# Expert rows of a mixture-of-experts layer: loaded in 32-feature pieces and turned on VectorE instead of TensorE

## The edit

The rows of a slot are loaded by four transfers, each of 32 features into 32 partitions: partition p of piece i holds, for each group n of 32 rows, the 32 features 32i to 32i + 31 of row 32n + p. VectorE's transpose, which turns every 32 x 32 block in place, then gives features on partitions and rows along the free axis. TensorE no longer transposes slots. Gate and row index, 8 bytes a row, are loaded for all slots by two transfers of their own. All 16 slots of the ring are loaded in this way ahead of the seventh w1; after it each w1 load is followed by the load of a slot ten ahead, if there is one.

```diff
--- before.py
+++ after.py
@@ -40,7 +40,8 @@
 AHEAD = 16
 PADS = 4
 FILLS = -(-SLOTS // PADS)
-PARTS = [(0, 2), (2, 8), (8, AHEAD)]
+METAS = [(0, 8), (8, SLOTS)]
+FIRST_TURNED = 2
 FIRST_MOVES = 4
 SPLIT = 14
 KF_MOVES = {i: 2 for i in range(FIRST_MOVES + 1, SPLIT)}
@@ -50,7 +51,6 @@
 Y_RING = 16
 W1_RING = 6
 X_RING = 4
-ACT_TURNED = 1
 H_RING = 4
 HID = 3
 TILED = NBATCH - 5
@@ -115,8 +115,9 @@
         x_all = sb("x_all", [P, NBATCH, K * D], F32)
         rows_all = sb("rows_all", [P, TILES, XW], F32)
         q_all = sb("q_all", [P, NBATCH * S], F32)
-        slots_all = sb("slots_all", [P, SLOT_RING, XW], F32)
+        slots_all = sb("slots_all", [P, SLOT_RING, D], F32)
         slots_flat = slots_all[:, :, :].rearrange("p j w -> p (j w)")
+        row_meta = sb("row_meta", [P, SLOTS, 2], F32)
         xnT = [slots_flat[:, n * CN:(n + 1) * CN] for n in range(2)]
         k_all = sb("k_all", [P, NBATCH * S], F32)
         v_all = sb("v_all", [P, TILES, VS], F32)
@@ -167,7 +168,6 @@
         gate_s = sb("gate_s", [P, TILES], F32)
 
         gated_b2 = [sb(f"gated_b2{n}", [P, D], F32) for n in range(2)]
-        slot_rows = [slots_all[:, u, :] for u in range(SLOT_RING)]
         w1_slot = [sb(f"w1_slot{u}", [P, I], F32) for u in range(W1_RING)]
         y_tok = w2_sb[:, :].rearrange("p (b n) -> p b n", b=NBATCH)
         v_flat = v_all[:, :, :].rearrange("p t n -> p (t n)")
@@ -196,7 +196,6 @@
         last_wo_bank = [feat[2][:, 0:K * D], feat[2][:, 512:512 + K * D]]
         keyed, queried, queried_too = feat[(SPLIT + 1) % 3], feat[(SPLIT + 2) % 3], feat[SPLIT % 3]
         hid_bank = [keyed[:, 0:I], queried[:, 0:I], queried[:, I:2 * I]]
-        xsT_bank = [keyed[:, I:I + P], kv_ps_t[:, 0:P]]
         y_bank = [o_ps_t[:, 0:D], queried_too[:, 0:D]]
 
         zeroed = sem("zeroed")
@@ -233,9 +232,9 @@
         yt_in = [sem(f"yt_in{n}") for n in range(len(YT_LOADS))]
         y_added, r_act = sem("y_added"), sem("r_act")
         slot_in = [sem(f"slot_in{u}") for u in range(SLOT_RING)]
-        x_part_in = [sem(f"x_part_in{n}") for n in range(len(PARTS))]
+        meta_in = [sem(f"meta_in{n}") for n in range(len(METAS))]
         w1_in = [sem(f"w1_in{u}") for u in range(W1_RING)]
-        xsT_ps, xsT_ready, xsT_act = sem("xsT_ps"), sem("xsT_ready"), sem("xsT_act")
+        xsT_ready = sem("xsT_ready")
         hid_ps, hid_ready = sem("hid_ps"), sem("hid_ready")
         b2_gated = sem("b2_gated")
         y_ps, y_ready = sem("y_ps"), sem("y_ready")
@@ -280,14 +279,11 @@
             due(eng, v_saved, min(n, CB * V_DVE) + max(0, n - CB * LATE))
             due(eng, v_dve, min(n, CB * LATE) - CB * V_DVE)
 
-        def rows_in(eng, j):
-
-            if j < AHEAD:
-                for n, (lo, hi) in enumerate(PARTS):
-                    if lo <= j < hi:
-                        eng.wait_ge(x_part_in[n], 16)
-            else:
-                eng.wait_ge(slot_in[j % SLOT_RING], 16 * (j // SLOT_RING))
+        def meta_loaded(eng, j):
+
+            for n, (lo, hi) in enumerate(METAS):
+                if lo <= j < hi:
+                    eng.wait_ge(meta_in[n], 16)
 
         def yt_loaded(eng, b):
 
@@ -348,15 +344,18 @@
                 due(sp, hid_ps, j - W1_RING + 1)
                 sp.dma_start(w1_slot[j % W1_RING][:, :], w1_rows[bass.ds(e * P, P), :]).then_inc(w1_in[j % W1_RING], 16)
 
-            def load_x_part(n):
-                lo, hi = PARTS[n]
-                sp.dma_start(slots_all[:, lo:hi, :], sorted_x[lo * P:hi * P, :].rearrange("(j p) w -> p j w", p=P)) \
-                    .then_inc(x_part_in[n], 16)
+            def load_meta(n):
+                lo, hi = METAS[n]
+                sp.dma_start(row_meta[:, lo:hi, :], sorted_x[lo * P:hi * P, D:XW].rearrange("(j p) w -> p j w", p=P)) \
+                    .then_inc(meta_in[n], 16)
 
             def load_slot(j):
                 u = j % SLOT_RING
-                sp.wait_ge(y_out[(j - SLOT_RING) % Y_RING], 16 * ((j - SLOT_RING) // Y_RING + 1))
-                sp.dma_start(slot_rows[u][:, :], sorted_x[j * P:(j + 1) * P, :]).then_inc(slot_in[u], 16)
+                due(sp, xsT_ready, j - SLOT_RING + 1)
+                for i in range(D // TB):
+                    sp.dma_start(slots_all[TB * i:TB * (i + 1), u, :].rearrange("p (n b) -> p n b", b=TB),
+                                 sorted_x[j * P:(j + 1) * P, TB * i:TB * (i + 1)].rearrange("(n p) b -> p n b", p=TB)) \
+                        .then_inc(slot_in[u], 16)
 
             stores = [0]
 
@@ -373,12 +372,16 @@
             for j in range(W1_RING):
                 load_w1(j)
             sp.wait_ge(x_moved, 16 * TILES)
-            for n in range(len(PARTS)):
-                load_x_part(n)
+            for j in range(4):
+                load_slot(j)
+            load_meta(0)
+            for j in range(4, AHEAD):
+                load_slot(j)
+            load_meta(1)
             for j in range(W1_RING, SLOTS):
                 load_w1(j)
-                if j + 2 >= AHEAD and j + 2 < SLOTS:
-                    load_slot(j + 2)
+                if j + AHEAD - W1_RING < SLOTS:
+                    load_slot(j + AHEAD - W1_RING)
             for j in range(SLOTS - Y_RING, SLOTS):
                 sp.wait_ge(y_out[j % Y_RING], 16 * (j // Y_RING + 1))
             for n, (lo, hi) in enumerate(YT_LOADS):
@@ -478,7 +481,7 @@
                 pool.wait_ge(y_ready, j + 1)
                 if j >= PADS:
                     pool.wait_ge(y_out[(j - PADS) % Y_RING], 16 * ((j - PADS) // Y_RING + 1))
-                pool.indirect_dma_start(token_y, bass.IndirectOffsetOnAxis(ap=slot_rows[j % SLOT_RING][:, D + 1:XW].bitcast(I32), axis=0),
+                pool.indirect_dma_start(token_y, bass.IndirectOffsetOnAxis(ap=row_meta[:, j, 1:2].bitcast(I32), axis=0),
                                         y_sb[j % Y_RING], None).then_inc(y_out[j % Y_RING], 16)
 
             for j in range(SLOTS):
@@ -686,8 +689,6 @@
                     out_project(i - 4)
                 if i == NBATCH - 1:
                     outputs(i - 2)
-                if i == SPLIT - 1:
-                    turn_slot(0)
                 if i >= 1:
                     key_values(i)
 
@@ -699,27 +700,13 @@
             def expert_in(j):
                 return pe.snap(expert_reg[j % REGS], min_val=0, max_val=E - 1)
 
-            def turned_in(j):
-                if j < ACT_TURNED:
-                    pe.wait_ge(xsT_act, j + 1)
-                else:
-                    pe.wait_ge(xsT_ready, j - ACT_TURNED + 1)
-
-            def turn_slot(j):
-                rows_in(pe, j)
+            def up(j):
+                bank = hid_bank[j % HID]
+                pe.wait_ge(w1_in[j % W1_RING], 16 * (j // W1_RING + 1))
+                pe.wait_ge(xsT_ready, j + 1)
                 if j == 0:
                     pe.wait_ge(k_act, 2 * SPLIT)
                     pe.wait_ge(k_dve, SPLIT)
-                if j == 1:
-                    pe.wait_ge(kv_ready, 2 * SPLIT)
-                if j >= 2:
-                    turned_in(j - 2)
-                pe.transpose(xsT_bank[j % 2], slot_rows[j % SLOT_RING][:, 0:D], ident[:, :]).then_inc(xsT_ps, 1)
-
-            def up(j):
-                bank = hid_bank[j % HID]
-                pe.wait_ge(w1_in[j % W1_RING], 16 * (j // W1_RING + 1))
-                turned_in(j)
                 if j == 1:
                     pe.wait_ge(q_act, 2 * SPLIT - 3)
                 if j == 2:
@@ -749,16 +736,11 @@
             pe.wait_ge(placed, 3)
             pe.wait_ge(w2_in, 16)
             up(0)
-            turn_slot(1)
-            turn_slot(2)
             up(1)
             read_expert(0)
-            turn_slot(3)
             for j in range(2, SLOTS):
                 up(j)
                 read_expert(j - 1)
-                if j + 2 < SLOTS:
-                    turn_slot(j + 2)
                 down(j - 2)
             read_expert(SLOTS - 1)
             down(SLOTS - 2)
@@ -898,14 +880,8 @@
                     act.activation(hidden_T[j % H_RING][:, a * P:(a + 1) * P], hid_bank[j % HID][:, a * P:(a + 1) * P], ACT.Gelu,
                                    bias=b1_T[:, bass.ds(e * IB + a, 1)]).then_inc(hid_ready, 1)
 
-            def save_xsT(j):
-                act.wait_ge(xsT_ps, j + 1)
-                act.activation(xsT[j % X_RING][:, :], xsT_bank[j % 2], ACT.Copy).then_inc(xsT_act, 1)
-
             for i in range(SPLIT):
                 attention(i)
-            for j in range(ACT_TURNED):
-                save_xsT(j)
             act.wait_ge(placed, 3)
             act.wait_ge(b1_ready, 1)
             for j in range(SLOTS):
@@ -1170,21 +1146,24 @@
                     place_gates()
                 if i == 5:
                     compare_slots()
+                if i == SPLIT - 1:
+                    for j in range(FIRST_TURNED):
+                        turn_slot(j)
                 mask_kv(i)
 
-            def save_xsT(j):
-                dve.wait_ge(xsT_ps, j + 1)
```

(17 more changed lines are left out.)

## The program it belongs to

```python
x = hidden_states.reshape(-1, h)                  # 4096 x 128
top_p, top_i = jax.lax.top_k(softmax(x @ wr + br), 2)
gate = top_p[:, 0] / (top_p[:, 0] + top_p[:, 1])
top1 = top_i[:, 0]
for e in range(8):
    hmid = gelu(x @ w1[e] + b1[e])                # w1[e]: 128 x 512
    hout = hmid @ w2[e] + b2[e]                   # w2[e]: 512 x 128
    out = out + where((top1 == e)[:, None], hout * gate[:, None], 0.0)
```

## Baseline

| | before |
|---|---|
| time, median of 3 runs | 201.42 us (201.27 to 204.29) |
| profiled execution: its own time | 201.21 us |
| its span | 199.2 us |
| TensorE matmul busy | 189.9 us (95%) |
| VectorE busy | 137.2 us (69%) |
| ScalarE busy | 134.0 us (67%) |
| GpSimd busy | 98.0 us (49%) |
| share of the chain that ended last on TensorE | 82% |
| w1 load, issue to landing (median) | 3.2 us |
| slot rows load, issue to landing (median) | 3.2 us |
| bytes moved by DMA | 29.92 MB |

### Profiler output for the unedited kernel

How to read it: one execution, slowest core, us unless ns; L and a number is a source line. 1 busy time by engine, 2 the same in 40 slices (tenths; PEclk the granted TensorE clock), 3 DMA queues, 4 the chain that set the end, 5 groups by cost and what they waited for, 6 DMA issues and landing times.

```text
span 199.2 us, 7101 instructions
## 1 busy us (share of the span) xinstructions
PE 189.9 (95%) x2335; PEld 151.8 (76%) x2335; DVE 137.2 (69%) x483; ACT 134.0 (67%) x322; POOL 98.0 (49%) x131
## 2 busy tenths in 40 slices
PE   6899999999999999999999999999999999999872
PEld 6575767566656666666589999999999999966651
DVE  5889996678978777777745555554555555469992
ACT  3278869698877777777757566565565665657741
POOL 4639750000277777777003545445455454453970
PEclk9999999999999999999999999999999999999998
DMA  4731599700691851111376568788777761117774
GB/s 127 225 117 14 159 214 176 115 5 0 201 275 60 253 167 51 58 57 57 84 200 178 184 161 229 204 213 207 201 227 205 210 195 41 42 42 242 233 237 137
DMA packets 28226, 29.92 MB, mean 150 GB/s; under 512 B 3984, under 2 KB 20912, under 8 KB 28192
## 3 DMA queue, kind: packets, MB, share of 16 engines
q1 hardware_dynamic: 25920, 24.79, 47.9%
q0 software_dynamic: 2272, 4.69, 6.8%
HBM read 20.02 MB, written 9.45 MB: 148 GB/s over the span
## 4 chain that ended last, share of the span: by engine, by line
PE 82%; DVE 7%; ACT 7%; issue 3%; POOL 0%; POOLq 0%; DVEq 0%; ACTq 0%
PE feat L729 18%; PE o_bank L743 9%; PE feat L743 9%; PE feat L576 7%; PE feat L594 7%; PE kv_bank L611 6%; PE o_bank L639 6%; PE o_bank L651 3%; PE feat L506 3%; PE feat L507 3%; PE feat L523 2%; PE kv_bank L621 2%; DVE attn_tok L1114 2%; PE o_bank L517 1%; PE feat L517 1%
## 5 line engine op out<-in xcount | busy, mean ns | idle before, releaser
L898 ACT ACTIVATE q_all<-feat,b_T 128x128 f32<-128x128 f32 x156 | 44.5, 369 | 28.9 <-PE feat L729 28.9
L481 POOL DMA_INDIRECT token_y<-k_all,slots_all x39 | 37.3, 957 | 45.8 <-DVE k_all L1194 44.9
L455 POOL DMA_INDIRECT sorted_x<-rows_all,place_i x32 | 31.4, 983 | 35.1 <-issue 35.1
L729 PE MATMUL feat<-v_all,w_slot 128*128 128x128 f32 x312 | 41.3, 275 | 0.4 <-issue 0.4
L729 PEld LDWEIGHTS feat<-v_all,w_slot 128*128 128x128 f32 x312 | 38.0, 192 | 0.8 <-issue 0.8
L1186 DVE SCALAR_TENSOR_TENSOR gated_b<-b_all,slots_all,out_row 128x128 f32<-128x128 f32 x39 | 13.8, 355 | 10.8 <-issue 10.8
L743 PE MATMUL o_bank<-w_sb,q_all 128*128 x160 | 21.2, 275 | 0.0
L838 ACT ACTIVATE k_feat<-feat 128x512 f32<-128x512 f32 x16 | 9.5, 596 | 16.1 <-PE feat L576 16.0
L743 PE MATMUL feat<-w_sb,q_all 128*128 x152 | 20.1, 275 | 0.0
L743 PEld LDWEIGHTS o_bank<-w_sb,q_all 128*128 128x128 f32 x160 | 19.4, 192 | 0.0
L576 PE MATMUL feat<-rw_bd,k_all 32*128 32x256 f32 x256 | 18.3, 400 | 0.2 <-ACT q_feat L851 0.2
(11 more groups left out here) (154 smaller groups left out, 319.7 us busy)
## 6 DMA issues: line engine op xcount, KB each, us to landing
w_slot<-in_w SPq DMA_DIRECT2D x39, 256.0 KB, 3.2
sorted_x<-ones_f SPq DMA_DIRECT2D x4, 650.0 KB, 11.9
x_all<-in_x SPq DMA_DIRECT2D x7, 256.0 KB, 4.0
slots_all<-sorted_x SPq DMA_DIRECT2D x23, 65.0 KB, 3.2
out<-x_all SPq DMA_DIRECT2D x5, 256.0 KB, 2.4
w_sb<-token_y SPq DMA_DIRECT2D x2, 512.0 KB, 5.3
w_sb<-token_y SPq DMA_DIRECT2D x1, 768.0 KB, 8.0
out<-x_all SPq DMA_DIRECT2D x6, 128.0 KB, 2.5
```

Of the source, the lines that this page charges most:

```text
L455: pool.indirect_dma_start(sorted_x, bass.IndirectOffsetOnAxis(ap=place_i[:, t:t + 1], axis=0), rows_all[:, t, :], None).then_inc(x_moved, 16)
L481: pool.indirect_dma_start(token_y, bass.IndirectOffsetOnAxis(ap=slot_rows[j % SLOT_RING][:, D + 1:XW].bitcast(I32), axis=0), y_sb[j % Y_RI ...
L729: ins = pe.matmul(bank[:, a * P:(a + 1) * P], w1_slot[j % W1_RING][:, a * P:(a + 1) * P], xsT[j % X_RING][:, :], start=True, stop=True)
L898: act.activation(hidden_T[j % H_RING][:, a * P:(a + 1) * P], hid_bank[j % HID][:, a * P:(a + 1) * P], ACT.Gelu, bias=b1_T[:, bass.ds(e * I ...
```

## Measured

Run time went up by 22.9%.

The changed kernel takes 248.19 us (median of 4 runs, 247.43 to 249.05) against 202.85 us before (201.27 to 204.42); the ratio is 1.229, 95% interval 1.223 to 1.235. It is slower by 45 us, and 230 us was forecast with 243 as the upper end. The median before was 201.42 us over three runs; the fourth took 204.42.

What follows compares the result with a forecast made beforehand. The prediction took TensorE to bound the kernel before, and SyncE to set the pace after the seventh w1's delay. Its sum was 201.4 + 21 + 8 - 1, about 230 us, range 215 to 243.

Steps and rivals of the forecast that it cites:

- TensorE bound before, and 0.11 us a slot won: Expert stage: TensorE busy throughout, 1.89 us a slot; removing the 0.11 us transpose is worth 4.3 us over 39 slots.
- The stall ahead of the seventh w1: The seventh w1 load, issued at about 128.7 behind SyncE's earlier transfers, delays that slot's up matmuls by about 21 us.
- two terms that were off: SyncE's queue ahead of the seventh w1: 64 issues, 27 us at 0.42; two loads of gates and indices, 5.8 us.
- The pace after it: SyncE's one w1 and four slot issues take about 2.2 us a slot against 1.89, 22 times: 7 to 8 us.
- The last ten slots win back 1 us: At the end of the expert stage, the last ten slots were to win back 1 us.
- Small packets as the upward risk: Small packets that crowd the 16 DMA engines would push the time over 235 us; no separate chance given.
- The way to a faster kernel: Four pieces issued nearly as fast as one load, seventh w1 in time: about 197 us; faster by over 2%, 0.05.

## Review

### Why the prediction was wrong in size and right in mechanism

The main cause of the measured outcome: SyncE issues one transfer after another, each transfer of slot rows holds its queue for about 0.47 us, gap included, with 32 packets as with 512, and the change raised these transfers from 26 to 156. The w1 loads stand behind them in the same queue, and TensorE waits for w1: 22.3 us are lost by the seventh slot, and 23 us over the next 22. With one transfer a slot and packets as small as in the change the kernel took 198.64 us instead of 248.19; with four transfers a slot and four times larger packets it took 247.48 us (one run). No run put the w1 loads ahead of later slots' rows in the queue.

**TensorE bound before, and 0.11 us a slot won: right.** The forecast was 4.3 us for 39 transposes. With one transfer a slot, the up matmuls start every 1.79 us instead of every 1.90. VectorE's block transpose took 302 ns in the changed kernel and 299 with one transfer a slot, against 292 for the copy that it replaced; in the latter kernel TensorE waited for it once, 0.77 us ahead of the first slot. In the Trainium skill, the page "VectorE: DVE Perf Modes", section "The three transpose paths", has 311 ns for VectorE and says that it turns 32 x 32 blocks only. Its figure is for bf16, and the 302 ns here are for f32; the block limit is what the change pays for with its four pieces.

**The stall ahead of the seventh w1: right in sum, from two terms that were off.** Forecast were 27 us for 64 issues and 5.8 us for the two loads of gates and indices, and a delay of 21 us; measured were 22.3. The 64 issues took 32.7 us, because an issue costs its 0.43 us plus 0.04 us to the next, and some last over a microsecond. The two small loads held SyncE for 0.43 us each: their duration had been scaled by the number of rows, and the queue did not go by rows. That the two errors cancelled is chance, not a sign that either term was right.

**The pace after it: the step that failed.** The forecast took 2.2 us a slot, made of one w1 issue and four slot issues with their gaps, and 7 to 8 us over 22 slots (22 times 0.31 is 6.8; the sum used 8). Measured were 2.94 us and 23 us. What was left out is work of the same queue that is no transfer: reading the expert's number, moving it to a register, and arithmetic for the address. The chain of the changed kernel shows it between the fourth piece of one slot and the w1 issue of the next:

```profile
182.18 0.43 SPq L356
182.62 0.04 issue
182.66 0.28 SPq L342
182.96 0.03 SPq L343
183.00 0.03 issue
183.03 0.05 SPq L345
183.07 0.04 issue
183.15 0.03 issue
183.18 0.84 SPq L345
```

L342 is the read of the expert's number, L343 the move, L345 first arithmetic for the address and then the issue. From 182.61 to 183.18 it is 0.57 us a slot; without it 0.05 us pass there, but the w1 issue itself then takes 0.43 us instead of 0.36, so its net cost is 0.45. Before the change this work was done while SyncE waited for TensorE anyway: its queue held a w1 issue and a row issue in 1.89 us, and the timeline showed only their two durations. Asked by its line, the same trace has the read of the expert's number as well: L346 of the kernel before, 39 times, 0.27 us each. Once the queue had no wait left, this work lengthened every round. With it taken out, by loading w1 from fixed addresses, the kernel ran in 236.3 us (one run), 11.9 us less, and a slot took 2.52 us instead of 2.94. The rest of the gap is the issues' own spacing (four pieces and a w1 issue without the register work took 2.37 us a slot, not 2.2) and the occasional long issue (0.12 us a slot: the changed kernel's usual slot is 2.82 us on the queue and its mean 2.94). With the slot at 2.94 us and nothing else changed, the sum is 201.4 + 21 + 23 - 1 = 244.4 us.

**The last ten slots win back 1 us: wrong, and small.** They lost 0.8 us: two more waits for w1, of 0.92 and 0.19 us, came before the slots ran at 1.79 us each.

**Small packets as the upward risk: wrong.** A time over 235 us was argued from small packets that crowd the 16 DMA engines. These windows, of the changed kernel and of the kernel before, have the DMA share as their last number but one:

```profile
150.00:200.00 50.00, 34.92 (x274) 31.64 (x272) 15.64 (x51) 19.49 (x70) 16.31 (x17) 1.00 0.56 133
...
120.00:150.00 30.00, 30.00 (x271) 30.00 (x270) 15.80 (x48) 18.18 (x64) 15.00 (x17) 1.00 0.79 213
```

The engines were busy 0.56 of the time, less than the 0.79 before, and with one transfer a slot as many small packets went through in 198.64 us. The time beyond 235 us came from the queue.

**The way to a faster kernel did not occur, for the reason on which it hung.** It asked that four pieces be issued nearly as fast as one load; they took 1.85 us against 0.43. The 197 us given for it are close to the 198.64 that one transfer a slot gave. The Trainium skill advises, on the page "DMA: Bandwidth & Descriptors" in its rules for kernel authors, against splitting a transfer by partition halves, since both halves use the same 16 DMA engines, and for one 128-partition transfer. The two kernels with four and with one transfer a slot agree, at 248.19 and 198.64 us, though here the loss came from issuing.

**The clock fell, which the forecast had not considered, and it cost nothing at the end.** While TensorE stood idle for 18 us its granted clock sank to 0.50, which is 1.2 GHz, and the first matmuls after it took twice as long:

```profile
120.00:125.00 5.00, 0.00 (x0) 0.00 (x0) 0.00 (x0) 0.00 (x0) 0.00 (x0) 0.57 0.26 34
125.00:130.00 5.00, 0.00 (x0) 0.00 (x0) 0.00 (x0) 0.00 (x0) 0.00 (x0) 0.50 0.26 32
130.00:135.00 5.00, 1.58 (x7) 1.58 (x8) 0.00 (x0) 0.00 (x0) 0.00 (x0) 0.50 0.73 78
```

These are windows of the changed kernel: start and end, width, busy time of TensorE, its weight loads, VectorE, ScalarE and GpSimd, then the granted clock, the DMA share and GB/s. The clock had fallen once before, to 0.66 on average from 110 to 115 us, after the idle 1.97 us ahead of slot 4. After the long stall two slots took 3.6 and 2.2 us, while the clock rose again (0.72 from 135 to 140 us), but the up matmuls of the tenth slot, at 141.91, waited 0.78 us for its w1 again. SyncE's queue had not waited for TensorE in between: its w1 issues started 2.82 to 2.85 us apart. So the slow matmuls were hidden behind it. This is read from the trace; no run tested it alone.

### What to carry to other kernels

Count the instructions of the issuing queue as those of an engine: add up all of them over one round, with register reads, address arithmetic and the gaps, and set that sum against the bounding engine's round. Work that hides in a queue's waits is free only as long as there are waits. When one load is cut into pieces for the sake of a layout, as here, the price is the number of transfers, and whatever stands behind them in the same queue pays it.

### What the runs showed of the hardware

- A transfer's hold on SyncE's queue did not follow its size between 8 and 64 KB or its packets between 32 and 512: 0.43 us, with 0.04 us to the next. The w1 loads of 256 KB in the changed kernel held it 0.36 us, and sixteen transfers of 2 KB near the kernel's start 0.36 us each, gap included. The load of gates and indices, 3,968 rows of 8 bytes, held it 0.43 us when the queue before it had been issuing small pieces, and 1.58 us in the kernel with one transfer a slot, where larger loads stood before it:

```profile
99.32 6.63 SPq L356 DMA_DIRECT2D slots_all<-sorted_x  x12
105.99 1.58 SPq L349 DMA_DIRECT2D row_meta<-sorted_x  x1
```

  What makes single issues last over a microsecond was not tried.
- Small packets do cost the DMA engines something, only not enough here. The changed kernel and the one with four transfers of 512 B packets a slot moved the same bytes; these lines of their pages give the packets of the plain loads and stores, their megabytes, and the time that they took as a share of the 16 engines' span:

```profile
q1 hardware_dynamic: 48000, 24.80, 42.2%
...
q1 hardware_dynamic: 33024, 24.80, 39.8%
```

  Times the spans, 245.4 and 245.5 us, that is 103.6 and 97.7 us on each engine: 5.9 us, or 0.15 us a slot, for 512 packets a slot in place of 128. Each of these two kernels was profiled once.
